# Turning a row of counted degrees into columns by small transfers instead of products on TensorE

**Trace summary.** How to read it: one execution, slowest core, us unless ns; L and a number is a source line. 1 busy time by engine, 2 the same in 40 slices (tenths; PEclk the granted TensorE clock), 3 DMA queues, 4 the chain that set the end, 5 groups by cost and what they waited for, 6 DMA issues and landing times. The chain is left out here.

```text
span 5082.6 us, 65499 instructions
## 1 busy us (share of the span) xinstructions
PE 3664.3 (72%) x20724; PEld 3186.0 (63%) x20724; DVE 1835.7 (36%) x5362; ACT 1476.5 (29%) x3684; POOL 3705.7 (73%) x3855
## 2 busy tenths in 40 slices
PE   6977776666666666665777664588768877787896
PEld 5866765555555555554556542487658767677786
DVE  7723224444444444442444321123112312222444
ACT  4711112222222222221222100144324333343332
POOL 2277777777777777776777777777777777777786
PEclk8988886666666666665666555599769978888998
DMA  4533332233223323323233223466546646666987
GB/s 145 161 102 109 107 98 84 86 88 88 86 86 91 87 86 90 88 85 107 79 89 92 79 76 93 119 191 187 173 123 197 189 144 184 182 180 189 240 219 186
DMA packets 494615, 646.32 MB, mean 127 GB/s; under 512 B 130888, under 2 KB 403559, under 8 KB 493895
## 3 DMA queue, kind: packets, MB, share of 16 engines
q1 hardware_dynamic: 336580, 372.13, 24.5%
q0 software_dynamic: 157696, 269.98, 19.4%
HBM read 474.54 MB, written 166.74 MB: 126 GB/s over the span
## 5 line engine op out<-in xcount | busy, mean ns | idle before, releaser
L650 POOL DMA_INDIRECT gathered_rows<-g_table,idx x3328 | 3164.8, 951 | 1019.8 <-issue 1012.3
L669 PE MATMUL bank<-onehot,gathered_rows 128*128 128x80 f32 x6656 | 1554.1, 344 | 1197.1 <-DMA gathered_rows<-g_table,idx 1174.1
L669 PEld LDWEIGHTS bank<-onehot,gathered_rows 128*128 128x128 f32 x6656 | 1264.0, 244 | 1536.9 <-DMA gathered_rows<-g_table,idx 1017.4
L713 DVE TENSOR_TENSOR aggT<-aggT,bank 128x80 f32 x416 | 98.9, 238 | 1170.3 <-PE bank L669 1159.8
L1779 PE MATMUL bank<-nodes,aggT 128*125 x1984 | 499.5, 396 | 13.2 <-ACT aggT L1832 8.3
L1779 PEld LDWEIGHTS bank<-nodes,aggT 128*125 128x125 f32 x1984 | 370.2, 197 | 65.2 <-issue 17.7
L1832 ACT ACTIVATE aggT<-bank,work 128x125 f32<-128x125 f32 x992 | 280.0, 368 | 366.7 <-PE bank L1794 291.8
L1794 PE MATMUL bank<-work,aggT 128*128 128x125 f32 x1984 | 287.9, 306 | 41.4 <-ACT aggT L1832 36.6
L1794 PE MATMUL bank<-work,nodes 128*128 128x125 f32 x1984 | 283.5, 303 | 37.2 <-ACT aggT L1832 36.9
L690 DVE TENSOR_TENSOR onehot<-bank,dstT 128x1280 f32<-128x1280 f32 x208 | 308.3, 1482 | 0.2 <-issue 0.2
L1945 POOL DMA_INDIRECT onehot<-expert_out_rows,slots x200 | 253.9, 1269 | 74.6 <-issue 56.2
(11 more groups left out here) (185 smaller groups left out, 4666.0 us busy)
## 6 DMA issues: line engine op xcount, KB each, us to landing
gathered_rows<-g_table,idx POOLq DMA_INDIRECT x3328, 2.5
aggT<-in_ffn_W SPq DMA_DIRECT2D x100, 512.0 KB
nodes<-in_ffn_W SPq DMA_DIRECT2D x91, 512.0 KB
expert_in_rows<-zeros SPq DMA_DIRECT2D x124, 250.0 KB
work<-expert_in_rows SPq DMA_DIRECT2D x124, 224.0 KB
expert_out_rows<-aggT SPq DMA_DIRECT2D x124, 224.0 KB
xnT_tiles<-gathered_rows SPq DMA_DIRECT2D x50, 250.0 KB, 2.8
more<-xnT_tiles SPq DMA_DIRECT2D x100, 125.0 KB, 2.2
```

The source lines that it names most:

```text
L650: nc.gpsimd.indirect_dma_start(self.rows[:, k, :], None, table, bass.IndirectOffsetOnAxis(ap=idx[par][:, e:e + 1], axis=0)).then_inc(got[k ...
L669: mm = nc.tensor.matmul(window[w][:, 0:SPAN], self.rows[:, k, :], onehot[par][:, e, :], start=(e % WIN == 0), stop=(e % WIN == WIN - 1))
```

**Old kernel.**

| what | before |
|---|---|
| time, median of 3 (lowest to highest) | 5090.26 us (5086.98 to 5096.22) |
| the profiled execution: its time / its span | 5084.4 us / 5082.6 us |
| TensorE busy over the span | 3664.3 us (72%) |
| VectorE busy | 1835.7 us (36%) |
| ScalarE busy | 1476.5 us (29%) |
| GpSimd busy | 3705.7 us (73%) |
| products that turn the row (line 556), first to last start | 64.5 to 232.6 us, 200 records |

**Reference program.**

```python
xn = _layernorm(x, axis=-1)
h = xn @ W1                                    # 12500 x 256 times 256 x 128
deg = segment_sum(ones, dst_with_loops)        # edges that end in each node, and its own loop
dinv = where(deg > 0, rsqrt(deg), 0.0)
msg = h[s] * (dinv[s] * dinv[d])[:, None]      # s, d: the two ends of each edge
```

**Change tried.** The two products with a 1 by 1 matrix that turned the row, and TensorE's wait for the counts, are gone. SyncE instead issues two transfers for each pair, SBUF to SBUF, each from 125 numbers in one partition to one number in each of 125 partitions of `dinv`. ScalarE's Ln waits for them and works in place, reading SBUF instead of PSUM; the copy that scales the product now waits for the product itself; GpSimd's clearing waits for Ln.

```diff
+                def turn_degrees(m):
+                    sp.wait_ge(s["added"], 2 * min(2 * m + 2 + LAG, NS) + 1)
+                    for b in range(2):
+                        at = (2 * m + b) * P
+                        sp.dma_start(self.dinv[:, 2 * m + b:2 * m + b + 1],
+                                     self.aggT[0:1, at:at + P]).then_inc(turned_in[m % 2], 16)
...
-                iterations((0, NP, load), (RX + 1, NP, store_turned), (RX + 3, NP, store_g1))
+                iterations((0, NP, load), (RX + 1, NP, store_turned), (RX + 2, NP, turn_degrees), (RX + 3, NP, store_g1))
...
                 def clear(m):
                     if (m + 1) % (CLEAR // 2) == 0:
-                        pool.wait_ge(s["h"], m + 1)
+                        pool.wait_ge(s["lnd"], m + 1)
...
                 def project(m):
                     pe.wait_ge(s["xnT"], m + 1)
-                    pe.wait_ge(s["added"], 2 * min(2 * m + 2 + LAG, NS) + 1)
                     if m > 1:
                         pe.wait_ge(s["g1"], 2 * m - 2)
-                    for b in range(2):
-                        at = (2 * m + b) * P
-                        nc.tensor.matmul(hbank[m % 2][0:P, 2 * F + b:2 * F + b + 1], self.aggT[0:1, at:at + P],
-                                         self.ones[0:1, 0:1], start=True, stop=True)
...
                 def log_of_degrees(m):
-                    act.wait_ge(s["h"], m + 1)
-                    nc.scalar.activation(self.dinv[:, 2 * m:2 * m + 2], hbank[m % 2][0:P, 2 * F:2 * F + 2], ACT.Ln,
+                    act.wait_ge(turned_in[m % 2], m // 2 * 32 + 32)
+                    at = self.dinv[:, 2 * m:2 * m + 2]
+                    nc.scalar.activation(at, at, ACT.Ln,
                                          bias=self.ones[0:P, 0:1]).then_inc(s["lnd"], 1)
...
                 def keep_g1(m):
+                    act.wait_ge(s["h"], m + 1)
                     act.wait_ge(s["dinv"], m + 1)
```

More of the change, by code:

```diff
@@ L411, in project @@
         g_st = self.sem("p1_g1_stored")
+        turned_in = [self.sem(f"p1_degrees_in{b}") for b in range(2)]
         take = self.carve(self.work)
```

**Predicted.** TensorE was taken to pace the projection stage before, a two-pair round trip of the columns after. To about 5,090 us it added 37 us for steady pairs, about 7 for the tail and perhaps a few for clearing: 5135 us, range 5088 to 5220.

**Effect.** The edit hardly moved the run time (+0.49%).

The changed kernel takes 5112.4 us (median of 5 runs, 5109.45 to 5118.06) against 5086.98 us for the kernel before in the same rounds (5085.56 to 5096.22). The ratio is 1.0049, 95% interval 1.0036 to 1.0061: slower by about 25 us.

What follows compares the result with a forecast made beforehand.

Steps and rivals of the forecast that it cites:

- the sign: Whole kernel: slower by over 0.2% at chance 0.80, within 0.2% at 0.14, faster by over 0.2% at 0.06.
- a round trip of the columns: Projection stage, loop over two pairs: 2.7 us issues, 4.8 landing, 1.1 ScalarE; 8.6 us, or 4.3 a pair against 3.54.
- the numbers land in under 3.0 us: Projection stage, strongest way to the other side: loop hides in 2 x 3.37 us, VectorE sets the pace, 5082 us.
- the steady pairs: Projection stage: some 46 pairs, each 0.8 us longer through the loop over two pairs, 37 us more.
- the tail: End of the projection stage, where pairs run free of VectorE's counting: the round trip costs another 7 us or so.
- The products on TensorE are worth at most 8 us: Projection stage: removing two products saves TensorE 0.51 us a pair, but VectorE lets only 0.17 show; at most 8 us.
- Seven issues at 0.38 us each: SyncE's queue: two stores, two loads, the store of turned tiles and two new transfers, 2.7 us within the two-pair loop.
- Clearing waits for Ln: GpSimd in the projection stage: clearing waits for Ln instead of the products, which may add a few us.

**Why the prediction was right and where it was wrong.**

The main cause of the measured outcome is the time that SyncE needs to issue the transfers. With the two new ones a pair asks for seven issues, 3.77 us back to back, more than the 3.54 us that a pair took before; with stalls and small delays of the queue it is 3.98 us. Over the first 44 pairs that is 44 x (3.98 - 3.54) = 19 us. The run that shows it is the kernel before with two such transfers a pair merely added, products kept and nobody waiting for them: it took 5113.5 us, against 5086.6 us without them and 5112.4 us for the changed kernel. With one of the two transfers left out, the changed kernel took 5089.7 us, and with both issued by GpSimd 5096.4 us.

The prediction had the sign and a range that held, but partly by luck. Its loss came from a round trip of the columns whose landing it put at 4.8 us. They landed in 1.4 us. The prediction itself named that case, "the numbers land in under 3.0 us", as the way to a faster kernel at 5082 us; the condition came true and the kernel was slower all the same, because another limit that it had not set up stood in the way.

Point by point:

- **Slower, 5135 us forecast, 5088 to 5220 us given.** It is slower, by 25 us. The forecast lay 45 us above the 5090 us that were known then (48 above the 5087 us of the comparison): 37 for the steady pairs, where 19 were measured, and about 7 for the tail, where 6 were.
- **The products on TensorE are worth at most 8 us, since VectorE is next.** Nothing measured contradicts it, and nothing of the 8 us could be seen, but no run takes away the products alone. With SyncE relieved by leaving out one transfer of two and no product left on TensorE, VectorE's last addition came at 228.46 us against 227.28 us before. VectorE was busy for 34.61 us of 40 there, not more than its 35.70 us before; TensorE, no longer full, waited for VectorE's one-hot rows instead. The bound was read from a single wait of 0.17 us in one pair; over 40 us of the kernel before VectorE was idle for 4.30 us, 0.38 us a pair, and by that the bound would be about 17 us (an estimate, 46 x 0.38).
- **A round trip over two pairs sets the pace: 2.7 us of issues, 4.8 us of landing, 1.1 us on ScalarE.** This is the step that failed. The columns land fast: in the changed kernel the first transfer of a pair is issued at 142.40 us, both issues have ended at 143.85 us, and ScalarE's Ln starts at 145.25 us, 1.40 us later. With the measured terms the loop is 3.77 + 1.40 + 1.24 = 6.4 us, short of the 7.5 us that two pairs now take, and short even of the 7.1 us that they took before. Giving the columns a whole pair more to land cut ScalarE's wait for them from 35.0 to 6.0 us, and the time stayed at 5110.9 us.
- **Seven issues at 0.38 us each.** The term was in the sum, at the wrong size and in the wrong place. The price of 0.38 us was read from one row, the store of the turned tiles; a transfer of 125 single numbers takes 0.71 us to issue, the loads 0.41 and the stores 0.47 us. Added up as 3.77 us and held against 3.54 us, this term alone would have given 44 x 0.23 = 10 us of the 19 us; the rest are the stalls and small delays, which the kernel before has as well but hides in the free time of its queue.
- **The tail costs 7 us.** It cost 6.1 us, and the size was right for another reason: there too SyncE sets the pace. Between 247.88 and 253.68 us its transfers come every 2.9 us, the sum of five issues without loads, where the last pairs before came every 1.6 us (copies at 231.32, 232.91 and 234.50 us), with TensorE at work throughout.
- **Clearing waits for Ln, a few us.** GpSimd waited 66.2 us in 10 places for Ln, against 38.0 us in 9 places for the products before. ScalarE waited only 3.1 us for GpSimd, in a stage that SyncE's queue paces. What the clearing costs was not tried by itself.

The Trainium skill says, in "DMA: Bandwidth & Descriptors", section "Issuing engines are not separate DMA queues", that issuing from several engines saves only the sequencer's time to start a transfer, "which is usually small relative to the DMA itself". Here one issue of 0.71 us was a quarter of the 2.85 us from the first issue to the use of the columns, and because issues on one queue add up while landings overlap, it set the pace of the stage.

What stays open: why an issue of 125 numbers costs 0.71 us, and what makes the stalls of 0.7 to 1.6 us, six between 80 and 225 us in the changed kernel and nine in the kernel before.

**What to carry to other kernels.**

A queue that only issues transfers is an engine like the others, although the table of busy times leaves it out: add up the lengths of its issues over one turn of the loop and hold the sum against the turn, before adding one more. When every engine waits a little for a different neighbour, look for the one list of rows in the timeline that has no gaps. A long wait for a transfer can be cured by more slack only if the transfer's flight is what is long; here its start was late.

**What the hardware showed that was not expected.**

- A transfer of 125 single numbers took 0.71 us to issue from SyncE, one of 250 KB in pieces of 1000 bytes 0.38 us, and GpSimd took 0.53 us for the former. It is counted as 130 packets on SyncE's queue and as 32 on GpSimd's. The Trainium skill says, in "DMA: Bandwidth & Descriptors", section "Why a DMA increments its semaphore by 16 and not by 1", that a transfer is split over the largest number of engines up to 16 that divides, on both of its sides, the outermost size that is not 1, and that on SyncE's path each engine in use adds one increment of the semaphore. For 125 on both sides that gives 5 engines; an estimate of one packet for each number and one for each increment, 125 + 5 = 130, agrees with the count on SyncE's queue.
- With the transfers issued by GpSimd the meeting of the engines at the end of the stage took 6.3 us longer (10.85 against 4.55 us from the last scaled copy to the next stage's first row on ScalarE). One trace shows it; the cause stays open.
- TensorE with pauses lost clock: in the windows of 120 to 160 us the granted clock was 0.91 after and 1.00 before. In the changed kernel, after an idle time of 2.19 us that ended at 145.45 us, the eight products that start at 147.99 us took 2.07 us instead of 1.14 us, and the granted clock from 147.90 to 150.10 us was 0.53, mostly the lower of its two levels (1.2 and 2.4 GHz). With the columns used one pair later the clock was 0.96 from 80 to 120 us and stayed at 1.00 from 120 to 200 us, and the whole took as long (5110.9 against 5112.4 us), so no cost of it can be seen here.
